# State-space convolution and quantized FFN on 8 cores: coupling matrices in place of a complex root, powers split 16 by 16, weights in halves

## The chip, the cores and the metric

The kernel runs on the 8 cores of one Trainium2 chip. Every core computes 16 of the 128 channels; no data passes between cores. The metric is the device time of the slowest core in microseconds (us). A change of 2% is about what a measurement of this kernel can tell from no change.

## The reference

Cut to what is computed. `x` is 32 x 128 x 2048 (batch, channel, position). The first part is a diagonal state-space layer of 64 complex modes per channel, given as a causal convolution; the second is a feed-forward layer over the 2048 positions with 8-bit style quantization (2048 to 1024 to 2048).

```python
dt = exp(log_dt);  A = -exp(log_A_real) + 1j * A_imag;  dtA = A * dt[:, None]
Ct = C * (exp(dtA) - 1) / A
K  = 2 * einsum('hn,hnl->hl', Ct, exp(dtA[:, :, None] * arange(2048))).real
y  = causal_convolution(x, K) + x * D[:, None]          # by FFT in the reference
y  = y * (arange(2048) < length)
# FFN on the 4096 rows y[b, h, :], in bf16
qg, sg = quant(y * inv_gate);  qu, su = quant(y * inv_up)      # per row: max|.|/127, round, clip
inter  = clip(silu((qg @ w_gate.T) * sg * s_wgate) * ((qu @ w_up.T) * su * s_wup), -10, 10)
qi, si = quant(bf16(inter) * inv_inter)
out    = x + (qi @ w_down.T) * si * s_wdown
```

## The kernel before

All five engines run programs written out by hand, one list per engine, with semaphores between them; the order of the calls at the end of each list is the schedule. An engine that waits holds up all that is behind it in its list. DMAs go out on two queues: the hardware queue of SP (the params, `x_conv`, the tables from `kpad`, residuals, results) and the software queue, whose DMAs GpSimd (POOL) issues: all weights, which are cast from float32 to bfloat16 on the way.

**The opening.** Before any convolution the core makes, for its 16 channels and 64 modes, `zr, zi`: the powers exp(dtA * 2^k). By doubling it grows from them `z_all` (32 powers, steps of one position, on DVE with the upper half on POOL) and `z32` (8 powers in steps of 32 positions, on POOL). Rows 0 to 63 hold real parts and rows 64 to 127 imaginary parts. `g` is the coefficient Ct times 2 * KSCALE and `gz` is g times one power. The kernel uses K on the first 256 positions directly: a small product of TensorE (PE) gives it in `k_ps`, it is split into two float16 parts (`k_st`), written to DRAM (`kpad`) and read back in a Toeplitz layout as `tab_t`. For positions further apart a super block of 256 positions hands a state to the next one: `tab_b` maps 256 inputs to the 64 complex modes, `lam` advances the state by 256 positions, and `tab_c` maps the state to the outputs. The kernel before makes `tab_c` symmetric: it takes the complex square root of `gz` on DVE (with two square roots on ScalarE, ACT), puts it into the factor `es`, and `tab_c` is the product `z_all * es` (`d_products`, `make_d`), in two float16 parts. `tab_b` is then just the transpose of `tab_c` (`turn_b`: 16 transposes on PE, `turned_b`: two copies on ACT).

**The groups.** The 16 channels are four groups of four (g, i or m in the code, CPG = 4). For group g: `high_part`, `low_part` split the input `x_conv` into two float16 parts (ACT, POOL); `states(g)` is the product with `tab_b`; seven states are advanced one by one (`high_states` on ACT, `low_states` on DVE, `double` on PE); `within` and `from_states` write the outputs of one channel into `y_ps`; `y_rows` (ACT) takes them out; `turn_y`, `scaled`, `largest`, `scale`, `rounded_gate`, `rounded_up`, `turn_q` quantize; `gate_up`, `silu`, `weighted`, `up`, `inner` and `down`, `result` are the FFN. The convolution of group g + 2 is woven into the FFN of group g. The first `gate_up(0, 0)` of PE is therefore the end of the opening: from there on PE is busy almost without a gap.

**The inputs.** `load_x(g, c)` loads channel c of group g into one of four slots and waits until `low_part` has read the slot's old content, so the loads of group 2 can go out only after those `low_part` calls of group 1. In SP's list they also stand behind the wait for `k_hi`, `k_lo` and `k_out` (the kernel in DRAM) and behind `load_t(0)`, `load_t(1)`.

**The small rows.** `spread` copies scale rows to all partitions (PE, then ACT).

```python
            sp.wait_ge(k_hi, 1)
            sp.wait_ge(k_lo, 1)
            ...
            load_t(0)
            load_t(1)
            for c in range(CPG):
                load_x(2, c)
```

## Time and profile before

| | |
|---|---|
| median of 3 runs | 220.03 us (216.39 to 232.58) |
| profiled execution | 219.75 us, span of its slowest core (core 0) 218.2 us |
| spans of the 8 cores | 207.6 to 218.2 us |
| PE busy | 178.0 us, 82% of the span |
| DVE, ACT, POOL busy | 142.7, 90.9, 103.7 us |
| software queue (weights) | 12.58 MB written, 37.2% of the 16 DMA engines |
| hardware queue | 15.29 MB, 28.3% |

The profiled execution's own time is 1.5 us above its span. All rows below are of that execution; a row of a timeline gives the start in us from the span's start, the busy time, and in brackets how long the engine had stood idle before it and who ended the wait.

### The profile page before, as it was taken

How to read it: one execution, taken by the hardware profiler on the slowest of the kernel's cores; microseconds unless marked ns; L12 is line 12 of the kernel's file. 1: busy time of each engine (PE TensorE's matmuls, PEld its weight loads, DVE VectorE, ACT ScalarE, POOL GpSimd, SP SyncE). 2: the span in 40 equal slices, each digit the busy share in tenths (PEclk: the TensorE clock that was granted, in tenths of full speed). 3: DMA queues.
4: the chain of work that ended last, by engine and by line, in shares of the span. 5: the costliest groups of instructions: out<-in, count | busy, mean ns of one | idle time of the engine just before them, and what ended most of it. 6: DMA issues, size and time to landing. Idle time of an engine off the chain costs nothing.

```text
span 218.2 us, 3509 instructions; the slowest of 8 cores (207.6 to 218.2 us)
## 1 busy us (share of the span) xinstructions
PE 178.0 (82%) x1319; PEld 103.1 (47%) x1333; DVE 142.7 (65%) x308; ACT 90.9 (42%) x144; POOL 103.7 (48%) x127
## 2 busy tenths in 40 slices
PE   0089996776788716989988699999999999999990
PEld 0033423554547504855646447454764455444450
DVE  6999999993211691064989199924639966348652
ACT  2645434446444135845742836461460343340100
POOL 8899669971940027940387086260000052040771
PEclk9999999799999995899999999999999999999997
DMA  4999999995689997199997025980001398000265
GB/s 88 211 208 196 167 157 164 211 156 100 96 138 188 208 229 160 46 153 161 165 161 134 3 91 198 199 187 5 0 3 39 101 136 285 20 0 0 81 175 131
DMA packets 16742, 28.10 MB, mean 129 GB/s; under 512 B 1740, under 2 KB 6092, under 8 KB 16470
## 3 DMA queue, kind: packets, MB, share of 16 engines
q0 software_dynamic: 5312, 12.58, 37.2%
q1 hardware_dynamic: 11414, 15.29, 28.3%
q8 instruction: 11, 0.18, 0.4%
q14 instruction: 5, 0.04, 0.1%
HBM read 36.24 MB, written 4.22 MB: 185 GB/s over the span
## 4 chain that ended last, share of the span: by engine, by line
PE 48%; DVE 25%; DMA 15%; ACT 5%; issue 4%; SPq 2%; ACTq 0%; DVEq 0%
PE mm_ps L1564 12%; DMA qT<-x_conv 11%; PE y_ps L1564 10%; PE y_ps L1604 5%; PE mm_ps L1604 5%; DMA kpad<-q_gate 4%; PE s_ps L1604 3%; DVE wd L1152 3%; PE y_ps L1492 2%; PE tp_ps L1546 2%; PE y_ps L1505 2%; DVE xs L938 2%; DVE q_gate L1263 2%; PE s_ps L1469 2%; DVE lam L1179 1%
## 5 line engine op out<-in xcount | busy, mean ns | idle before, releaser
L1214 DVE TENSOR_TENSOR xs<-tp_ps,inv_gu 128x1024 f32<-128x1024 bf16 x16 | 18.7, 1218 | 23.4 <-PE tp_ps L1522 23.4
L1564 PE MATMUL y_ps<-wu,qT 128*128 128x512 bf16 x124 | 28.5, 379 | 0.2
L1564 PE MATMUL mm_ps<-wg,qT 128*128 128x512 bf16 x122 | 28.4, 379 | 0.3
L648 POOL TENSOR_SCALAR xs<-xs,rs 128x2048 f32<-128x2048 f32 x4 | 7.9, 1978 | 35.4 <-DVE rs L1230 35.4
L643 POOL TENSOR_TENSOR q_gate<-q_gate,sw_u 128x512 f32<-128x512 f32 x8 | 10.0, 1270 | 24.4 <-ACT q_gate L779 24.4
L513 POOL TENSOR_TENSOR u<-x_stage,u 128x512 f16<-128x512 f32 x8 | 9.5, 1196 | 24.3 <-ACT u L714 24.2
L1564 PEld LDWEIGHTS mm_ps<-wg,qT 128*128 128x128 bf16 x128 | 12.1, 98 | 13.2
L1221 DVE TENSOR_REDUCE amax<-xs 128x1 f32<-128x2048 f32 x8 | 18.2, 2278 | 0.1
L1564 PEld LDWEIGHTS y_ps<-wu,qT 128*128 128x128 bf16 x128 | 11.9, 98 | 12.8
L1619 PE MATMUL tp_ps<-wd,pick 10*128 10x512 f32 x8 | 7.4, 1072 | 11.5 <-DMA wd<-s_down 11.5
L1164 DVE SCALAR_TENSOR_TENSOR xst<-s_ps,sign,xst 128x128 f16<-128x128 f32 x21 | 7.2, 344 | 14.2 <-ACT xst L747 14.2
L755 ACT ACTIVATE y<-y_ps 128x512 bf16<-128x512 f32 x16 | 9.3, 596 | 15.4 <-PE y_ps L1505 15.3
L747 ACT ACTIVATE xst<-s_ps,sign 128x128 f16<-128x128 f32 x21 | 7.7, 366 | 15.7 <-PE s_ps L1469 11.0
L772 ACT ACTIVATE qT<-tp_ps 128x1024 bf16<-128x1024 int16 x12 | 11.6, 1017 | 4.5 <-PE tp_ps L1546 4.5
L761 ACT ACTIVATE xs<-xs,rs 128x2048 f32<-128x2048 f32 x4 | 8.0, 1994 | 9.8 <-DVE rs L1230 9.8
L1604 PE MATMUL mm_ps<-wd,tab_t 128*128 128x512 bf16 (+1 forms) x54 | 11.6, 363 | 0.1
L1469 PEld LDWEIGHTS s_ps<-xst,lam 128*128 128x128 f16 x216 | 7.4, 96 | 8.6 <-issue 7.1
L1492 PE MATMUL y_ps<-u,tab_t 128*128 128x512 f16 x36 | 9.7, 379 | 2.1 <-DVE xs L1250 1.1
L1250 DVE SCALAR_TENSOR_TENSOR xs<-y_ps,sc,q_gate 128x512 bf16<-128x512 f32 x8 | 6.0, 748 | 7.8 <-PE y_ps L1564 7.8
L1604 PE MATMUL y_ps<-wd,tab_t 128*128 128x512 bf16 x47 | 11.0, 379 | 0.1
L714 ACT ACTIVATE u<-x_stage 128x512 f16<-128x512 f32 x8 | 5.0, 640 | 13.5 <-DMA x_stage<-x_conv 13.4
L1469 PE MATMUL s_ps<-xst,lam 128*128 128x32 f16 x216 | 8.2, 176 | 2.5 <-DVE xst L1164 2.5
(262 smaller groups left out, 400.4 us busy)
## 6 DMA issues: line engine op xcount, KB each, us to landing
wg<-w_gate POOLq DMA_DIRECT2D x4, 1024.0 KB, 22.5
wu<-w_up POOLq DMA_DIRECT2D x4, 1024.0 KB, 30.3
wd<-w_down POOLq DMA_DIRECT2D x4, 1024.0 KB, 18.3
x_stage<-x_conv SPq DMA_DIRECT2D x10, 256.0 KB, 6.8
inv_gu<-x_tok SPq DMA_DIRECT2D x2, 1024.0 KB, 10.7
out<-inv_gu SPq DMA_DIRECT2D x7, 256.0 KB, 3.2
qT<-x_conv SPq DMA_DIRECT2D x6, 256.0 KB, 7.9
tab_t<-kpad SPq DMA_DIRECT2D x3, 512.0 KB, 6.9
```

The costliest lines, as they stand in the source:

```text
L513: pool.tensor_tensor(out=u_of[g][:, c, 1, :], in0=x_slots[slot_of(n)], in1=u_of[g][:, c, 0, :], op=ALU.subtract).then_inc(u_lo, 1)
L643: pool.tensor_tensor(out=gate, in0=gate, in1=sw_u[:, part], op=ALU.mult).then_inc(weighed, 1)
L648: pool.tensor_scalar(xs[:, 1, :], xs[:, 1, :], rs[:, 1:2], ROUND, ALU.mult, ALU.add).then_inc(t_ready[1], 1)
L755: act.activation(y[:, :, c, :], y_ps[:, c % 2, :].rearrange("p (i b) -> p i b", b=B), ACT.Copy, scale=1.0 / KSCALE).then_inc(y_ready, 1)
L761: act.activation(xs[:, 0, :], xs[:, 0, :], ACT.Copy, scale=rs[:, 0:1], bias=ROUND).then_inc(t_ready[0], 1)
L772: act.activation(qT[:, n // 2, 8 * (n % 2):8 * (n % 2) + 8, :].rearrange("p k t -> p (k t)"), qT_ps[i][n].bitcast(I16), ACT.Copy).then_inc ...
L1214: last = dve.tensor_tensor(out=xs[:, g, part], in0=tp_ps[:, half, :], in1=inv_gu[:, g, part], op=ALU.mult)
L1221: dve.tensor_reduce(amax[:, g:g + 1], xs[:, g, :], axis=AX.X, op=ALU.max, apply_absolute_value=True).then_inc(amax_ready, 1)
L1469: last = pe.matmul(s_of[g][:, c, B * n + B:B * n + 2 * B], lam_of[g][:, w, c, :, :].rearrange("p f n -> p (f n)"), xst_of[g][:, v, c, B * ...
L1492: pe.matmul(y_ps[:, s, :], tab_t_g[:, c, w, 0:P], u[:, c, v, :], start=(w == 0 and v == 0), stop=False, skip_group_check=True)
L1564: last = pe.matmul(gu_ps[n], qT[:, g, k, :], w[:, k, 512 * half:512 * half + 512], start=(k == 0), stop=(k == NB - 1))
L1604: last = pe.matmul(dn_ps[m][n][:, 0:width], qiT_of[m % 2][:, k, :], wd[:, k, first:first + width], start=(k == 0), stop=(k == KIN - 1))
```

## The change

1. **No root.** `tab_c` is made from the bare powers (`es` starts at one), and `turn_b(g)` is a real product of PE: a coupling matrix `m_of[g]`, made on POOL by `coupling(g)` from `i64` and `g16` (two float16 parts of `gz`, turned into real and imaginary rows by ACT), times `tab_c`. That is 24 matmuls per group in place of 16 transposes, in float32, so `tab_b` is split again: `high_b` on ACT, `low_b` on DVE, where `turned_b` was two plain copies. `turn_b(g)` now also waits for `m_ready`. `m_of[g]` lies in the room of `xst_of[g]`.
2. **16 by 16 powers.** `z_all` holds 16 powers, `es` 16 in steps of 16; both are grown with three multiplications and one addition per level in place of four and two. `z_all` is all on DVE, `es` all on POOL.
3. **Who makes the first tables.** All of `d_of[0]` and `d_of[1]` is now DVE's; POOL made half of the first and a quarter of the second.
4. **Opening reordered.** The scale rows are loaded ahead of `x_conv`; `high_part(0, ...)`, `spread`, `keep_warm`, `turn_b(1)`, `states(1)` and others stand at new places; ACT loads the Silu table right after the sines; on ACT only `high_part(2, 0)` and `(2, 1)` stand ahead of `y_rows(1, 0)`, and `high_c(2)` comes after `y_rows(1, 1)`.
5. **Weights.** `load_w` issues two transfers of half the size. The first three quarters of the gate weights go out at about the old places, the last quarter after `rotation(0)`, and all four of the up weights after `low_part(1, 3)`; before, two of those four went out in the opening.

The diff, cut to its core:

```diff
-LOG_C, NC_E = 5, 32
-LOG_F, NC_F = 3, SUPER // NC_E
+LOG_C, NC_E = 4, 16
+LOG_F, NC_F = 4, SUPER // NC_E
...
             def load_w(g, k):
                 w, src = ((wg, w_gate), (wu, w_up))[g]
-                pool.dma_start(w[:, k:k + 4, :], src[k:k + 4, :, :]...).then_inc(w_in[g], 16)
+                for at in (k, k + 2):
+                    pool.dma_start(w[:, at:at + 2, :], src[at:at + 2, :, :]...).then_inc(w_in[g], 16)
...
+            def coupling(g):
+                if room_before[g] is not None:
+                    pool.wait_ge(conv_done, CPG * (room_before[g] + 1))
+                for v in range(2):
+                    pool.tensor_tensor(
+                        out=m_of[g][:, v, :, :, :].rearrange("p c f n -> p (c f) n"),
+                        in0=i64[:, :].unsqueeze(1).to_broadcast([P, 2 * CPG, MODES]),
+                        in1=g16[:, v, CPG * g:CPG * g + CPG, :]...to_broadcast([P, 2 * CPG, MODES]),
+                        op=ALU.mult).then_inc(m_ready, 1)
...
+            pool.wait_ge(g16_ready, 1)
+            coupling(0)
+            for c in range(CPG):
+                low_part(0, c)
             rotation(0)
+            load_w(0, 12)
+            coupling(1)
             for c in range(CPG):
                 low_part(1, c)
+            load_w(1, 0)
+            load_w(1, 4)
             load_w(1, 8)
             load_w(1, 12)
             make_d(2)
             low_part(2, 0)
             low_c(2)
+            coupling(2)
...
             low_part(3, 1)
             low_c(3)
+            coupling(3)
...
-            def turned_b(g):
+            def high_b(g):
                 for n in range(2):
                     act.wait_ge(bT_done, 2 * g + n + 1)
-                    act.activation(tab_b[:, 2 * n:2 * n + 2, :, :]..., turn_16[g][...], ACT.Copy).then_inc(tb_ready, 1)
+                    act.activation(tab_b[:, 2 * n:2 * n + 2, 0, :], b_ps[g][:, 2 * n:2 * n + 2, :], ACT.Copy).then_inc(tb_hi, 1)
...
+            def low_b(g, n):
+                hs = slice(2 * n, 2 * n + 2)
+                dve.wait_ge(tb_hi, 2 * g + n + 1)
+                dve.tensor_tensor(out=tab_b[:, hs, 1, :], in0=b_ps[g][:, hs, :], in1=tab_b[:, hs, 0, :],
+                                  op=ALU.subtract).then_inc(tb_ready, 1)
...
             low_states(0, 3) ... low_states(1, 6)
             scaled(0, 0); largest(0, 0); scale(0, 0); scaled(0, 1)
+            low_b(2, 0)
+            low_b(2, 1)
             largest(0, 1)
...
                 result(i - 2, 2)
                 if more:
+                    low_b(i + 1, 0)
+                    low_b(i + 1, 1)
                     low_states(i + 1, 0)
                 result(i - 2, 3)
...
             def turn_b(g):
+                pe.wait_ge(m_ready, 2 * g + 2)
...
-                    for w in range(2):
-                        for odd in range(2):
-                            last = pe.transpose(turn_16[g][:, at:at + P], tab_c_of[g][...], ident16[:, :])
+                    for odd in range(2):
+                        for w, v in PARTS:
+                            last = pe.matmul(b_ps[g][:, c, P * odd:P * odd + P], tab_c_of[g][...],
+                                             m_of[g][:, v, c, :, :]..., start=(w == 0 and v == 0), stop=(w == 1))
```

POOL's list from `rotation(0)` to `low_part(2, 0)` and `low_c(2)`. `wu` and `wg` are weights, `lam` is a `rotation`, `wd` is the room in which the first tables lie, and `u` or `wd<-x_stage` or `<-qT` is a `low_part`. Before:

```order
L625 TENSOR_TENSOR lam<-i,lam 128x512 x2
L513 TENSOR_TENSOR wd<-x_stage,wd 128x512 x2
L513 TENSOR_TENSOR wd<-qT,wd 128x512 x2
L482 DMA wu<-w_up 128x4x1024 x2
L612 TENSOR_TENSOR wd<-z_all,es 128x1024 x2
L616 TENSOR_TENSOR wd<-wd 128x1024
L513 TENSOR_TENSOR u<-x_stage,u 128x512
L633 TENSOR_TENSOR tab_c<-wd,tab_c 128x4x256
L513 TENSOR_TENSOR u<-x_stage,u 128x512
L513 TENSOR_TENSOR u<-qT,u 128x512 x2
```

And now (`wd<-i,g` and `xst<-i,g` are `coupling(1)` and `coupling(2)`):

```order
L616 TENSOR_TENSOR lam<-i,lam 128x512 x2
L492 DMA wg<-w_gate 128x2x1024 x2
L587 TENSOR_TENSOR wd<-i,g 128x512 x2
L524 TENSOR_TENSOR wd<-x_stage,wd 128x512 x2
L524 TENSOR_TENSOR wd<-qT,wd 128x512 x2
L492 DMA wu<-w_up 128x2x1024 x8
L603 TENSOR_TENSOR wd<-z_room 128x1024 x2
L607 TENSOR_TENSOR wd<-wd 128x1024
L524 TENSOR_TENSOR u<-x_stage,u 128x512
L624 TENSOR_TENSOR tab_c<-wd,tab_c 128x4x256
L587 TENSOR_TENSOR xst<-i,g 128x512 x2
L524 TENSOR_TENSOR u<-x_stage,u 128x512
```

Eight transfers of up weights stand ahead of the product of group 2 where two of double size stood, and `coupling(2)` stands between `low_c(2)` and the three last `low_part` calls of group 2.

ACT's list around `y_rows(1, ...)` (`y<-y_ps`); `u<-x_stage` and `u<-qT` are `high_part(2, ...)`, `tab_c<-wd` is `high_c(2)`, `tab_b<-mm_ps` the copy out of `turn_b(2)` and `xs<-xs,rs` is `rounded_gate(0)`. Before:

```order
L755 ACTIVATE y<-y_ps 128x16x32
L714 ACTIVATE u<-x_stage 128x512 x2
L714 ACTIVATE u<-qT 128x512
L730 ACTIVATE tab_c<-wd 128x4x256
L755 ACTIVATE y<-y_ps 128x16x32 x2
L714 ACTIVATE u<-qT 128x512
L755 ACTIVATE y<-y_ps 128x16x32
L736 ACTIVATE tab_b<-mm_ps 128x1024 x2
L755 ACTIVATE y<-y_ps 128x16x32
L761 ACTIVATE xs<-xs,rs 128x2048
```

And now:

```order
L734 ACTIVATE wd<-mm_ps,sign 128x4x32 x2
L704 ACTIVATE u<-x_stage 128x512 x2
L742 ACTIVATE y<-y_ps 128x16x32 x2
L718 ACTIVATE tab_c<-wd 128x4x256
L704 ACTIVATE u<-qT 128x512
L748 ACTIVATE xs<-xs,rs 128x2048
L704 ACTIVATE u<-qT 128x512
L742 ACTIVATE y<-y_ps 128x16x32
L724 ACTIVATE tab_b<-mm_ps 128x2x256 x2
L742 ACTIVATE y<-y_ps 128x16x32
```

Two instead of three input channels and no table stand ahead of the first `y_rows` of group 1, and `rounded_gate(0)` stands ahead of the last two of them.

POOL's list at group 3, from the sum of `make_d(3)` on. Before:

```order
L616 TENSOR_TENSOR tab_b<-tab_b,d_last 128x1024
L513 TENSOR_TENSOR u<-x_stage,u 128x512 x2
L633 TENSOR_TENSOR tab_c<-tab_b,tab_c 128x4x256
L513 TENSOR_TENSOR u<-x_stage,u 128x512 x2
L625 TENSOR_TENSOR lam<-i,lam 128x512 x2
L648 TENSOR_SCALAR xs<-xs,rs 128x2048
```

And now:

```order
L607 TENSOR_TENSOR tab_b<-tab_b,d_last 128x1024
L524 TENSOR_TENSOR u<-x_stage,u 128x512 x2
L624 TENSOR_TENSOR tab_c<-tab_b,tab_c 128x4x256
L587 TENSOR_TENSOR xst<-i,g 128x512 x2
L524 TENSOR_TENSOR u<-x_stage,u 128x512 x2
L616 TENSOR_TENSOR lam<-i,lam 128x512 x2
```

`coupling(3)` stands behind `low_c(3)`, ahead of the last two `low_part` calls.

## Rows read from the trace of the kernel before

**Rows 1.** The cores: span and mean granted TensorE clock.
```profile
core 0: 218.2 us, clock 0.969
...
core 4: 207.6 us, clock 0.977
```

**Rows 2.** The chain that ended last, core 0: start, length, what.
```profile
46.54 7.75 DMA kpad<-q_gate
...
57.88 23.42 DMA qT<-x_conv
```

**Rows 3.** PE's timeline, core 0: turn_y(0), convolve(1, 2), gate_up(0, 0).
```profile
72.06 1.07 PE L1522 MATMUL tp_ps<-ident,y 128*128 128x128 bf16 x16 [0.69 <-ACT y L755]
...
83.52 1.44 PE L1492 MATMUL y_ps<-wd,qT 128*128 128x512 f16 x3 [6.44 <-ACT y L755]
...
94.90 1.67 PE L1564 MATMUL mm_ps<-wg,qT 128*128 128x512 bf16 x7
```

**Rows 4.** PE's timeline, core 4: turn_y(0), convolve(1, 2), turn_b(2), gate_up(0, 0).
```profile
71.21 1.07 PE L1522 MATMUL tp_ps<-ident,y 128*128 128x128 bf16 x16 [0.69 <-ACT y L755]
...
75.22 0.81 PE L1492 MATMUL y_ps<-wd,qT 128*128 128x512 f16 x3
...
76.77 1.06 PE L1438 MATMUL mm_ps<-ident,tab_c 128*128 128x128 f16 x16
...
83.85 1.89 PE L1564 MATMUL mm_ps<-wg,qT 128*128 128x512 bf16 x8
```

**Rows 5.** PE's timeline, core 2: convolve(1, 2), gate_up(0, 0).
```profile
81.04 0.81 PE L1492 MATMUL y_ps<-wd,qT 128*128 128x512 f16 x3 [4.64 <-ACT y L755]
...
91.31 1.02 PE L1564 MATMUL mm_ps<-wg,qT 128*128 128x512 bf16 x4
```

**Rows 6.** Windows, core 2: PE, PEld, DVE, ACT, POOL busy, granted clock, DMA.
```profile
81.00:84.00 3.00, 2.96 (x19) 2.28 (x20) 1.86 (x3) 1.39 (x3) 3.00 (x3) 0.63 0.96 143
```

**Rows 7.** DVE alone in a window (busy, clock, DMA), core 0.
```profile
20.20:30.45 10.25, 9.84 (x37) 1.00 1.05 170
```

**Rows 8.** DVE's timeline, core 0: first table's products, sum, low parts.
```profile
30.45 2.14 DVE L1152 TENSOR_TENSOR wd<-z_all,es 128x512 f32<-128x512 f32 x2
32.63 1.42 DVE L1171 TENSOR_TENSOR wd<-wd 128x512 f32<-128x512 f32 x1
...
38.26 1.99 DVE L1158 TENSOR_TENSOR tab_c<-wd,tab_c 128x512 f16<-128x512 f32 x2
```

**Rows 9.** ACT's timeline, core 0: high_states(0, 0).
```profile
45.08 0.37 ACT L747 ACTIVATE xst<-s_ps,sign 128x128 f16<-128x128 f32 x1 [2.63 <-PE s_ps L1457]
```

**Rows 10.** POOL's timeline, core 0: rotation(0), low_part(1, 3), low_c(2), rotation(2).
```profile
39.66 3.20 POOL L625 TENSOR_TENSOR lam<-i,lam 128x512 f16<-128x512 f16 x2
...
53.53 1.15 POOL L513 TENSOR_TENSOR wd<-qT,wd 128x512 f16<-128x512 f32 x1 [4.42 <-ACT wd L714]
...
82.97 2.12 POOL L633 TENSOR_TENSOR tab_c<-wd,tab_c 128x1024 f16<-128x1024 f32 x1 [4.65 <-ACT tab_c L730]
...
88.38 2.04 POOL L625 TENSOR_TENSOR lam<-i,lam 128x512 f16<-128x512 f16 x2
```

**Rows 11.** The line of load_w, issues in 54 to 60, with their landings, core 0.
```profile
L482 POOL DMA_DIRECT2D wu<-w_up x2: 760/784/808, 54.6 to 55.4; - x2
...
DMA to landing us min/median/max: 16.5/21.1/25.7
```

**Rows 12.** The line of load_wd and its landings, core 0.
```profile
L485 POOL DMA_DIRECT2D wd<-w_down x4: 721/736/768, 90.5 to 94.7; - x4
...
DMA to landing us min/median/max: 11.0/18.3/24.9
```

**Rows 13.** PE's timeline, core 0: down(0, 0), turn_b(3).
```profile
125.87 3.40 PE L1604 MATMUL mm_ps<-wd,tab_t 128*128 128x512 bf16 x15
...
130.83 1.06 PE L1438 MATMUL s_ps<-ident,tab_c 128*128 128x128 f16 x16
```

**Rows 14.** POOL's timeline, core 0: low_c(3).
```profile
128.50 2.13 POOL L633 TENSOR_TENSOR tab_c<-tab_b,tab_c 128x1024 f16<-128x1024 f32 x1
```

407 lines of the change are left out of this document (175 added, 232 removed).

## The prediction

> **What bounds the kernel now.** I read the spans of all cores first, then the chain of waits of the slowest, then PE's timeline, because PE is the engine with the most work and everything after its first `gate_up` follows from when that starts.
>
> The cores run the same program on the same amount of data, yet their spans lie 10.6 us apart [rows 1]. The chain of core 0 shows where: the kernel table goes to DRAM in 7.75 us from 46.54, and the last piece before the FFN is a load of `x_conv` that takes 23.42 us from 57.88 [rows 2]. ACT waits for these loads ahead of `y_rows(1, 0)`, and PE for ACT: 6.44 us before `convolve(1, 2)`, so `gate_up(0, 0)` starts at 94.90 [rows 3]. Core 4 has no such wait. It starts `turn_y(0)` at 71.21, core 0 at 72.06, but `gate_up(0, 0)` at 83.85 [rows 3, 4]. From that start to the end of the span core 0 takes 218.2 - 94.9 = 123.3 us and core 4 takes 207.6 - 83.85 = 123.8. So the time is: start of `turn_y(0)` (call it T), plus T to `gate_up(0, 0)` (22.84 on core 0, 12.64 on core 4), plus 123.3. I price each of these.
>
> **The opening up to T: 2.1 us earlier.** On DVE the stretch from the third growth step to the first table product, 20.20 to 30.45, is full: 37 instructions in 9.84 us [rows 7]. Nearly all is the root and the factor made from it. What stays or comes is the last growth step, about 1.6 us, two masks of 0.75 and a small difference of 0.2; with 0.6 us saved just before it the products start at about 20.2 - 0.6 + 1.6 + 1.5 + 0.2 = 22.9, that is 7.5 us earlier. DVE now makes both halves of the first table: 2 x (2.14 + 1.42) = 7.1 us [rows 8], to 30.0. Low part, fix of the kernel, low part (1.99 for the two [rows 8]) and the kernel's own low part give `k_lo` at 32.7. The kernel table leaves at about 33 in place of 46.5 [rows 2], which is worth nothing for T by itself but a lot below.
>
> Then DVE gives back most of it. It makes the whole table of group 1: by the rate of rows 8 (1.07 us per 512, 1.42 per sum of 512, the larger sum somewhat less than twice that) 2.3 + 2.3 + 2.4 = 7.0 us; and `low_b(0)`, 2 x 1.0 (as the `tab_c` low parts of the same shape [rows 8]). `d_ready` comes at 32.7 + 7.0 + 2.0 = 41.7. On ACT `high_c(1)`, 1.06 us, stands ahead of `high_states(0, 0)`, which so starts at about 43.0, against 45.08 [rows 9]: 2.1 us earlier, though the states themselves are ready near 40. From here to T PE has the same doublings, spreads and convolutions as before; `turn_b(1)` costs eight more matmuls (0.45 us), and the two `low_b(1)` stand between `turn_b(1)` and `states(1)`, which waits for `low_part(1, 3)` (53.53 before [rows 10], about 52.8 now) in either case. I take T = 72.06 - 2.1 = 70.0. Bounds: 0.5 us earlier if `low_part(1, 3)` sets it alone, 4.5 if the order on ACT and DVE costs nothing.
>
> **T to the first gate_up: 19.2 in place of 22.8.** The loads of group 2 now leave SP when `low_part(1, ...)` frees their slots, since the kernel table is out long before: about 41, 42, 47 and 53, where before all left from 55.4 on, behind `tab_t`. Even with the 23.42 us of rows 2 the last lands at 76, and it is needed near T + 9 = 79. The wait for `x_conv` is gone on every core. What is late next is `coupling(2)`. ACT runs `y_rows(1, 1)` after `convolve(1, 1)`, T + 4.2 to T + 4.85, then `high_c(2)`, 1.05, then POOL `low_c(2)`, 2.12 [rows 10], to T + 8.05, then `coupling(2)`. That is two instructions of the form of `rotation`: 3.20 us in one row and 2.04 in another [rows 10]; the first ran beside a busy DVE, the second beside an idle one. DVE is through with `scaled(0, 1)` by T + 8.4 and then waits for `low_b(2)`, so I take 2.04 and get `m_ready` at T + 10.1; with 3.20 it is T + 11.3. The Trainium skill (GPSIMD Engine Reference, specifications) says that GpSimd's ports into the SBUF are shared with VectorE and contended by its two-input instructions; the two rows agree, and by that rule my placement of DVE's idle stretch is what decides between the two values.
>
> PE reaches `turn_b(2)` at T + 5.6 on core 4 (76.77 - 71.21 [rows 4]), so it stands 4.5 us. Core 4 then needs 83.85 - 76.77 = 7.08 us to `gate_up(0, 0)` [rows 4], which holds for PE at full clock. Added to it are eight matmuls, 0.45 (0.89 of spacing for 16 [rows 13]) and what `low_b(2)` and the last `low_part(2, 3)` (at T + 13.6) leave uncovered, about 0.2; the `turn_q` wait of 0.37 is gone. T + 10.1 + 7.4 = T + 17.5. The clock: core 2 had stood 4.64 us, was granted 0.63 of full speed in the next 3 us, and needed 10.27 us from `convolve(1, 2)` to `gate_up` [rows 5, 6] where core 4 needed 8.63 [rows 4]. So a wait of this length costs up to 1.7 us: T + 19.2, `gate_up(0, 0)` at 89.2, 5.7 earlier than core 0 and 5.3 later than core 4. Bounds T + 17.5 (no clock loss) and T + 20.9 (slow coupling, half clock).
>
> **Behind DVE's new wait.** `low_b(2)` holds `largest(0, 1)` until about T + 14; its reduce, `scale` and `rounded_up(0)` end near T + 20, and `turn_q(0, 1)` wants that at T + 23. No cost. If that cover of 3 us were gone, it would stand between the first two `gate_up`.
>
> **Group 3: 2.4 us later.** `turn_b(3)` starts at 130.83, as soon as POOL's `low_c(3)` (128.50 for 2.13) is over [rows 13, 14]. Now `coupling(3)` lies between: 2.04, minus 0.2 of slack, 1.9 of PE idle. Eight matmuls add 0.45. `low_b(3)` after `high_b(3)` is mostly beside the last `down(0, 3)`, 0.1 to 0.3 us shows. Sum 2.4; bounds 1.4 (later waits of PE absorb some) and 3.0 (3.20 for the coupling). In groups 0 and 1 the couplings have cover from POOL's early place. ACT gains 0.8 us per group from copies of half the size, and the Silu table load leaves the FFN; neither ends a wait there, so nothing.
>
> **The weights.** Each of the two late up transfers lands 16.5 and 25.7 us after issue, 71.1 and 81.1 [rows 11], so the queue gives 1 MB per about 10 us beside the `x_conv` loads. Four now go out from about 53: 70, then 8 to 10 us each, the last at 94 to 100. `gate_up(0, 2)` wants them at 89.2 + 9.3 = 98.5. Then come the down weights, issued from T + 16.5 = 86.5: before, the first landed after 11.0 and the last after 24.9 [rows 12], 119.6, where `down(0, 0)` started at 125.87 [rows 13]. Now `down(0, 0)` is at 89.2 + 31 = 120.2. Behind up weights that end at 94 to 96, four more at 6.0 us each (three took 18.1 before, from 101.5 to 119.6 [rows 12]) end at 118 to 120. I take 0 and keep 0 to 4. That the halves move no differently from the wholes I assume: same bytes, same rows. POOL pays at most 0.8 us per issue [rows 12]; eight of them, 6.4 us, delay `make_d(2)` to 66, needed at T + 4.9 = 75.
>
> The Trainium skill (DMA: Bandwidth & Descriptors, Anatomy of one DMA, and Rules for kernel authors) gives a fixed cost of about 2.0 us per such DMA and asks for at least 1 MiB each, which speaks against this change. By it four extra transfers of up weights would bring the last to 102 to 108 and the down weights behind them to 126 or more, and the time to about 223; it lies between the forecast and the second rival.
>
> **The sum**, against the profiled execution's own 219.75 (span 218.2 and 1.5 around it): -2.1 - 3.6 + 2.4 + 0 = -3.3, 216.45. I forecast 216.5. The median of the runs, 220.03, is almost that execution's time. The bounds add up to 219.75 - 4.5 - 5.3 + 1.4 = 211.3 and 219.75 - 0.5 - 1.9 + 3.0 + 4 = 224.3.
>
> **Rivals.**
> - *The coupling is hidden.* If `high_c(2)` and `low_c(2)` get through earlier than ACT's order suggests, or POOL runs the coupling at once, every core behaves as core 4 does now: T + 13.5, `gate_up(0, 0)` at 83.5, and 83.5 + 123.3 + 2.4 + 1.5 = 210.7. For it: the span of core 4 [rows 1]. Against: `high_c(2)` stands behind `y_rows(1, 1)` in one list, which no luck in timing can change. 211 to 213.
> - *The software queue takes the wait's place, and the kernel is slower.* If the up weights need 10 us per MB, as rows 11 show beside other traffic, and the down weights behind them 8, the last lands at 100 + 32 = 132, 11.8 after `down(0, 0)` wants it: 228. For it: 8 MB leave in one stretch where 6 MB left before, with a pause. Against: `x_conv` is out of the way, and the down weights took 6.0 us per MB. It decides from a last landing after 120.2, and over 2% is lost from about 128.
> - *The opening gives nothing.* `low_part(1, 3)` or DVE's longer list holds T at 72, and the rest is as forecast: 218.5.
>
> **How the numbers follow.** Forecast 0.56, coupling hidden 0.18, queue 0.12, no gain in the opening 0.14. A measurement here can tell about 2% from no change, 215.6 and 224.4 around 220.03. Faster than that are the first rival and the lower quarter of the forecast, 0.18 + 0.16 = 0.34; slower is the queue, 0.12 with a little of the rest 0.01; within 2% is 0.53. The range of 8 in 10 goes from 211.0, into the first rival, to 222.0, which leaves out the queue's case and the worst sum of the bounds.
>
> **What would show it.** In the profile after: `kpad` written near 33; `x_conv` absent from the chain; `turn_y(0)` near 70; PE waiting 4 to 5 us for POOL ahead of `turn_b(2)` on all cores, and 2 ahead of `turn_b(3)`; `gate_up(0, 0)` near 89; the spans of the cores within 3 us of each other. I am wrong if PE waits for `wu` or `wd` in `gate_up(0, 2)` or `down(0, 0)`, or if the rest after `gate_up(0, 0)` is not 123.3 + 2.4.

## The result, and the profile after

The changed kernel takes 230.49 us (median of 4 runs, 229.14 to 231.13), the kernel before 219.37 beside it: ratio 1.0574, 95% interval 1.041 to 1.0739. It is slower, and far outside the 211 to 222 us that were forecast. The profiled execution took 230.92 us. Some executions of any of these kernels show one die at a lower clock and take longer; the ratios leave them out, the medians do not.

First the cores, as in [rows 1]: the fastest and the slowest.

```profile
core 2: 217.8 us, clock 0.992
...
core 5: 229.3 us, clock 0.962
```

All eight are slower than the fast cores of before, so what was lost is not lost on single cores only. By the parts of the prediction, on core 5:

| us | before, core 0 | forecast | after, core 5 | off by |
|---|---|---|---|---|
| T, start of `turn_y(0)` | 72.06 | 70.0 | 79.10 | +9.1 |
| T to `gate_up(0, 0)` | 22.84 | 19.2 | 21.1 | +1.9 |
| from there to the end | 123.3 | 125.7 | 129.1 | +3.4 |

**The opening.** DVE's timeline, where [rows 7] and [rows 8] were full of arithmetic: start, length, line, operation, and in brackets the idle time before it and what ended it.

```profile
20.10 0.21 DVE L1012 TENSOR_SCALAR ends<-len_col,ends 128x1 f32<-128x1 int32 x1 [7.76 <-DMA len_col<-lens]
...
26.62 0.36 DVE L1076 TENSOR_SCALAR tab_b<-tab_b 1x16 f32<-1x16 f32 x1 [1.43 <-DMA tab_b<-d_row]
...
30.64 2.65 DVE L1098 TENSOR_TENSOR wd<-z_room 128x512 f32<-128x512 f32 x2
33.32 1.41 DVE L1124 TENSOR_TENSOR wd<-wd 128x512 f32<-128x512 f32 x1
34.66 3.19 DVE L1098 TENSOR_TENSOR wd<-z_room 128x512 f32<-128x512 f32 x2
...
45.53 4.60 DVE L1098 TENSOR_TENSOR wd<-z_room 128x1024 f32<-128x1024 f32 x1
```

DVE stands 7.76 us for four loads of some hundred bytes (`len_col`), and 1.43 for `d_row`. The first table's products start at 30.64, where 22.9 was forecast; two products of 128x512 take 2.65 and then 3.19 us in place of 2.14, and the second product of 128x1024 takes 4.60. In the kernel before, the sum with `len_col` ran at 14.19 without a wait: the loads landed 6.7 us after issue, now 12.3. `high_states(0, 0)` follows at 52.38 ([rows 9]: 45.08).

**The middle.** PE's timeline: `turn_y(0)`, the first piece of `convolve(1, 0)`, `turn_b(2)`; compare [rows 3, 4].

```profile
79.10 1.87 PE L1478 MATMUL tp_ps<-ident,y 128*128 128x128 bf16 x16
...
80.76 1.49 PE L1448 MATMUL y_ps<-wd,qT 128*128 128x512 f16 x3
...
90.71 2.72 PE L1389 MATMUL mm_ps<-xst,tab_c 128*128 128x128 f16 x24 [4.37 <-POOL xst L587]
```

The wait for `x_conv` is gone, and PE stands 4.37 us for POOL's coupling, as forecast. But on this core it is at half clock already at T (window and its length, busy time and count of PE, PEld, DVE, ACT and POOL, granted clock, DMA share and GB/s):

```profile
79.10:82.10 3.00, 3.00 (x27) 2.17 (x24) 2.29 (x3) 1.41 (x3) 1.16 (x1) 0.50 1.07 183
90.70:93.70 3.00, 2.99 (x26) 2.72 (x27) 0.69 (x1) 0.83 (x2) 3.00 (x3) 0.50 1.08 186
```

The second of these is on every core, in the stretch around `turn_b(2)`. The first is not: in the 2 us from T the granted clock is 0.50 to 0.57 on cores 1, 5 and 7, where T to `gate_up(0, 0)` is 20.8 to 21.4 us, and 1.00 on the other five, where it is 18.6 to 20.0.

**Group 3.** PE: `down(0, 0)`, `turn_b(3)`, `states(3)` ([rows 13] has the first two).

```profile
131.23 3.62 PE L1560 MATMUL mm_ps<-wd,tab_t 128*128 128x512 bf16 x16
...
138.35 1.50 PE L1389 MATMUL s_ps<-xst,tab_c 128*128 128x128 f16 x24 [1.77 <-POOL xst L587]
...
143.75 4.10 PE L1413 MATMUL s_ps<-u,tab_b 128*128 128x224 f16 x24 [2.18 <-DVE tab_b L1118]
```

DVE: the reduce of `largest(2, 0)`, the first product of `result(0, 2)`, `low_b(3)`.

```profile
138.37 2.27 DVE L1167 TENSOR_REDUCE amax<-xs 128x1 f32<-128x2048 f32 x1
...
140.95 0.74 DVE L1242 SCALAR_TENSOR_TENSOR y_ps<-y_ps,sc_i,sw_d 128x512 f32<-128x512 f32 x1
...
142.33 1.28 DVE L1118 TENSOR_TENSOR tab_b<-s_ps,tab_b 128x512 f16<-128x512 f32 x2
```

The 1.77 us for the coupling are there; after them come 2.18 us for `low_b(3)`, which DVE can't start before its reduce and `result(0, 2)` are over, and then `states(3)` takes 4.10 us where before it took 2.49 (core 2 has the same 2.18 and keeps its clock: 2.46). From `down(0, 0)` to `gate_up(1, 0)` it is 16.5 us; before it was 10.2.

### The profile page after: what moved, and what is told of

It reads as the page before. It is cut to its first block, busy times and chain, and to the rows that moved or that the text cites. A ratio compares the mean times of both kernels' runs of the same rounds, so it can differ in the third digit from the quotient of the medians.

```text
span 229.3 us, 3549 instructions; the slowest of 8 cores (217.8 to 229.3 us)
## 1 busy us (share of the span) xinstructions
PE 183.1 (80%) x1359; PEld 107.0 (47%) x1359; DVE 142.1 (62%) x273; ACT 86.4 (38%) x151; POOL 110.5 (48%) x131
## 4 chain that ended last, share of the span: by engine, by line
PE 53%; DVE 21%; DMA 7%; ACT 6%; issue 5%; SPq 4%; POOL 2%; DVEq 0%; ACTq 0%; POOLq 0%
PE mm_ps L1520 11%; PE y_ps L1520 10%; DMA tab_b<-d_row 7%; DVE wd L1098 5%; PE y_ps L1448 4%; PE y_ps L1560 3%; PE mm_ps L1560 3%; PE s_ps L1413 3%; PE y_ps L1461 3%; DVE xs L1160 3%; PE s_ps L1560 3%; PE tp_ps L1581 3%; PE s_ps L1425 2%; PE tp_ps L1502 2%; SPq L428 2%
## 5 line engine op out<-in xcount | busy, mean ns | idle before, releaser
L1520 PE MATMUL y_ps<-wu,qT 128*128 128x512 bf16 x128 | 29.2, 379 | 0.0
L1520 PE MATMUL mm_ps<-wg,qT 128*128 128x512 bf16 x128 | 29.1, 379 | 0.0
L1160 DVE TENSOR_TENSOR xs<-tp_ps,inv_gu 128x1024 f32<-128x1024 bf16 x16 | 18.6, 1216 | 12.5 <-PE tp_ps L1478 12.4
L524 POOL TENSOR_TENSOR u<-x_stage,u 128x512 f16<-128x512 f32 x8 | 10.0, 1265 | 13.1 <-ACT u L704 13.1
L1389 PE MATMUL mm_ps<-xst,tab_c 128*128 128x128 f16 x48 | 5.5, 310 | 11.7 <-DVE tab_c L1104 7.3
L759 ACT ACTIVATE qT<-tp_ps 128x1024 bf16<-128x1024 int16 x12 | 11.6, 1018 | 4.5 <-PE tp_ps L1502 4.5
L1413 PE MATMUL s_ps<-u,tab_b 128*128 128x224 f16 x72 | 10.5, 322 | 3.3 <-DVE tab_b L1118 2.2
L1098 DVE TENSOR_TENSOR wd<-z_room 128x512 f32<-128x512 f32 (+1 forms) x6 | 12.2, 2053 | 0.0
L1560 PE MATMUL mm_ps<-wd,tab_t 128*128 128x512 bf16 (+1 forms) x56 | 12.1, 364 | 0.0
L1413 PEld LDWEIGHTS s_ps<-u,tab_b 128*128 128x128 f16 x72 | 8.5, 121 | 5.4 <-DVE tab_b L1118 2.6
## 6 DMA issues: line engine op xcount, KB each, us to landing
wd<-w_down POOLq DMA_DIRECT2D x4, 1024.0 KB, 20.3
tab_t<-kpad SPq DMA_DIRECT2D x3, 512.0 KB, 11.5
```

The costliest lines, as they stand in the source:

```text
L524: pool.tensor_tensor(out=u_of[g][:, c, 1, :], in0=x_slots[slot_of(n)], in1=u_of[g][:, c, 0, :], op=ALU.subtract).then_inc(u_lo, 1)
L759: act.activation(qT[:, n // 2, 8 * (n % 2):8 * (n % 2) + 8, :].rearrange("p k t -> p (k t)"), qT_ps[i][n].bitcast(I16), ACT.Copy).then_inc ...
L1098: last = dve.tensor_tensor(out=to, in0=z_all[:, f, hs, :].unsqueeze(2).to_broadcast([P, m, NC_F, NC_E]), in1=es[:, f, hs, :].unsqueeze(3). ...
L1160: last = dve.tensor_tensor(out=xs[:, g, part], in0=tp_ps[:, half, :], in1=inv_gu[:, g, part], op=ALU.mult)
L1413: last = pe.matmul(s_of[g][:, c, 0:SCOLS].rearrange("p (k b) -> p k b", b=B), tab_b[:, c, w, P * odd:P * odd + P], blocks(u_of[g][:, c, v, ...
L1520: last = pe.matmul(gu_ps[n], qT[:, g, k, :], w[:, k, 512 * half:512 * half + 512], start=(k == 0), stop=(k == NB - 1))
```

## The experiments

Eighteen kernels ran. The ratios are against the kernel before, on the same chip. In the group of e13 to e16 that kernel took 228.9 us, in all others 218.1 to 218.7. Those four ratios can't be set beside the others. e9 and e10 carry the four moves of e7 and the SP order of e5 as well, e11 is e9 with one move more, and e13 to e15 carry the four moves of e7.

| run | us | ratio (95%) |
|---|---|---|
| e1 waits late | 223.4 | 1.023 (1.018 to 1.029) |
| e2 wholes | 227.25 | 1.044 (1.038 to 1.049) |
| e3 before + halves | 212.6 | 0.974 (0.969 to 0.978) |
| e4 coupling first | 226.88 | 1.041 (1.037 to 1.045) |
| e5 rows behind | 225.79 | 1.034 (1.028 to 1.040) |
| e6 low_b first | 228.07 | 1.045 (1.037 to 1.052) |
| e7 four moves | 217.82 | 0.997 (0.994 to 1.001) |
| e8 e7, wholes | 215.34 | 0.985 (0.980 to 0.991) |
| e9 weights early, wholes | 220.12 | 1.014 (1.008 to 1.020) |
| e10 e9, halves | 219.49 | 1.004 (1.000 to 1.008) |
| e11 e9, states first | 220.16 | 1.011 (1.003 to 1.019) |
| e12 POOL waits | 230.42 | none (2 runs) |
| e13 weights between, wholes | 222.82 | 0.974 (0.970 to 0.978) |
| e14 e13, halves | 220.1 | 0.961 (0.957 to 0.965) |
| e15 e13, rows behind | 223.93 | 0.975 (0.968 to 0.981) |
| e16 before, rows ahead | 216.51 | 0.946 (0.943 to 0.950) |
| e17 before, x_conv first | 211.73 | 0.969 (0.962 to 0.977) |
| e18 e17, halves | 211.45 | 0.968 (0.962 to 0.974) |

### The opening: which waits, and what makes them

**e1**: the waits for small loads leave DVE's path.

```
-            dve.wait_ge(len_in, 16 * CPG)
-            ... ends[:, 0:1] = len_col + ends[:, 1:2]
-            dve.wait_ge(drow_in, 16)
-            ... drow scaled
-            dve.wait_ge(inv_in, 16 * 8)      # and both masks
+            # the scaling before the add to k_ps; the rest behind k_lo
```

> The changed kernel with its three waits for small loads taken off DVE's path to the first table: the sum with len_col and the two masks (with their waits for len_col and the inv rows) stand behind k_lo, the scaling of d_row just before the add that uses it. Theory A (the opening is late because DVE waits 7.76 us for len_col and 1.43 us for d_row): zr starts near 14.3 in place of 20.2, the first table products near 21, k_lo near 34, turn_y(0) 7 to 9 us earlier on the slowest core; with the rest as it is, 222 to 224 us. Rival B (DVE beside GpSimd is what makes the opening long, and something else is late next): zr is early, but turn_y(0) gains under 3 us: 227 to 230.

T comes at 69.1 to 70.9 us on all cores (after: 71.8 to 79.2), and the time falls to 223.4. Theory A. PE's rows of core 4, for the same three places as above:

```profile
70.64 1.05 PE L1477 MATMUL tp_ps<-ident,y 128*128 128x128 bf16 x16
...
80.72 2.72 PE L1388 MATMUL mm_ps<-xst,tab_c 128*128 128x128 f16 x24 [4.38 <-POOL xst L587]
...
90.41 1.89 PE L1519 MATMUL mm_ps<-wg,qT 128*128 128x512 bf16 x8
```

`turn_b(2)` starts at T + 10.08, `gate_up(0, 0)` at T + 19.8. So the changed kernel has about the forecast T once these waits are gone. PE's clock is full behind T on this core (1.00 in the 3 us from 70.6) and on six others, which are at T + 19.5 to 20.0; core 6 is again at 0.50, and at T + 21.2. The low clock behind T is thus worth about 1.4 us, most of the 1.9 in the table's second line, but the waits in the opening are not shown to be its cause: five cores had the waits without it, and one has it without the waits.

**e5** and **e16** take SP's order alone, in both directions: the changed kernel with the rows of the scales behind the `x_conv` loads (shown), and the kernel before with them ahead.

```
 sp.dma_start(par, params)
-for src, n in ((s_gate, 2), ...): sp.dma_start(rows_t ...)
 for c in range(CPG): load_x(0, c)
+for src, n in ((s_gate, 2), ...): sp.dma_start(rows_t ...)
```

> The changed kernel with the rows of the scales issued behind the first x_conv loads on SP, as in the kernel before. Theory A (what stands ahead of the small loads on SP's queue decides when they land): len_col lands within 8 us of its issue, DVE waits under 2 us for it, and turn_y(0) comes 4 to 7 us earlier: 224 to 227. Rival B (the place of the weight transfers on GpSimd's queue does it, a second one behind the first in the kernel before, now four selects and a product later): DVE's wait stays at 6 us or more and the time within 1 us of 230.5.

> The kernel before with the rows of the scales ahead of the first x_conv loads on SP, and nothing else. Theory A (this order alone makes the small loads late): DVE waits 4 us or more for len_col, turn_y(0) is 3 to 6 us later and the time 2 to 5 us longer. Rival B (it takes the weights' new place on GpSimd's queue too): DVE's wait is under 2 us and the time within 1 us of the kernel before.

In e5 `len_col` lands after 7.8 us, DVE waits 1.3 to 3.2 (after: 3.8 to 8.1), T is 71.1 to 74.1, 225.8 us: theory A, though on four cores the wait stays above the 2 us it named. In e16 the reordering alone brings the wait into the kernel before (core 1):

```profile
19.42 0.21 DVE L1012 TENSOR_SCALAR ends<-len_col,ends 128x1 f32<-128x1 int32 x1 [6.11 <-DMA len_col<-lens]
```

`len_col` lands after 11.6 us there, and T goes from about 72 to between 75.2 and 77.9. So four small transfers put ahead of the 1 MB of `x_conv` make what stands behind that megabyte some 5 us later. Nothing else of the change is needed for it. e16's theory A was right on the wait and wrong in its sum: the kernel is 5.4% faster than the kernel before. On every core its `gate_up(0, 0)` comes 12.6 to 13.4 us behind T, which is the place that the section on `x_conv` below looks at. Most of the 5.4% is the 228.9 us of that chip; against the 218 to 219 us of the others, 216.5 would be about 1%.

**e12** asks whether POOL slows DVE down: POOL waits for DVE's `k_lo` ahead of its coupling.

```
             pool.wait_ge(g16_ready, 1)
+            pool.wait_ge(k_lo, 1)
             coupling(0)
```

> The changed kernel in which GpSimd starts coupling(0) and the low parts only after k_lo. One look, for the duration of DVE's first table products. Theory A (DVE's two-input instructions of fp32 slow down beside GpSimd's): the two products of 128x512 take 2.1 us a pair in both halves, in place of 2.65 and 3.19, their sums 1.1 in place of 1.41 and 1.53, the low parts of tab_c 1.0 in place of 1.64 and 1.44, so k_lo comes 3 us earlier than 42.8. The time itself is longer, since the work of GpSimd starts later: 232 to 240. Rival B (the layout of es and z_room in the changed kernel makes the products slower): the durations stay.

DVE's rows on core 7, which answer to those of the changed kernel above, and one of POOL's, its `rotation(0)`:

```profile
30.12 1.72 DVE L1099 TENSOR_TENSOR wd<-z_room 128x512 f32<-128x512 f32 x2 [0.53 <-POOL z_room L567]
...
32.79 1.81 DVE L1099 TENSOR_TENSOR wd<-z_room 128x512 f32<-128x512 f32 x2
...
36.97 1.20 DVE L1099 TENSOR_TENSOR wd<-z_room 128x1024 f32<-128x1024 f32 x1
...
44.15 1.46 DVE L1099 TENSOR_TENSOR wd<-z_room 128x1024 f32<-128x1024 f32 x1
...
50.91 6.04 DVE L1149 TENSOR_TENSOR wd<-i,lam 128x512 f16<-128x512 f16 x2
```

```profile
44.48 4.00 POOL L616 TENSOR_TENSOR lam<-i,lam 128x512 f16<-128x512 f16 x2
```

The pairs take 1.72 and 1.81 us in place of 2.65 and 3.19. Even that is not DVE alone, as POOL is in three two-input instructions of its own (lines 578 to 580) until 33.45; on core 5, where POOL is through at 31.70, the second pair takes 1.28:

```profile
33.50 1.28 DVE L1099 TENSOR_TENSOR wd<-z_room 128x512 f32<-128x512 f32 x2
```

The two products of 1024 take 1.20 and 1.46 us in place of 1.72 and 4.60. Both have POOL beside them, but both start first, 0.2 and 0.3 us ahead of POOL's next instruction; behind the second, POOL's two fp16 products take 4.00 us in place of the 2.04 of [rows 10]. `k_lo` is made at 37.0, not 42.8. Theory A on the durations; its 232 to 240 us were too much, the time is that of the changed kernel. The 6.04 us are DVE's `rotation(1)`, two fp16 products which take 1.28 when POOL is idle; POOL's coupling and low parts now run beside them. In the changed kernel POOL's own rows tell the same:

```profile
44.76 2.05 POOL L587 TENSOR_TENSOR wd<-i,g 128x512 f16<-128x512 f16 x2
46.77 2.27 POOL L524 TENSOR_TENSOR wd<-x_stage,wd 128x512 f16<-128x512 f32 x2
55.90 1.16 POOL L524 TENSOR_TENSOR wd<-qT,wd 128x512 f16<-128x512 f32 x1 [6.87 <-ACT wd L704]
```

POOL works until 49.04 and then stands idle. DVE's product starts at 45.53 and ends at 50.13, 1.1 us behind POOL's end, and 1.20 us is what such a product took in e12 when it came first. It made no headway while POOL was in two-input instructions. The Trainium skill (SBUF — State Buffer, SBUF: two separate sides) says that the port pair these two share is an exclusive lock, not a bandwidth split, and that whichever starts first has it for the whole instruction; the rows of both kernels agree, the 4.60 and the 6.04 with POOL first, the 4.00 with DVE first.

### The couplings and low_b

**e4**: coupling ahead of `low_c`, in groups 2 and 3. **e6**: `low_b(3)` ahead of `result(0, 2)`.

```
-            low_c(2)
             coupling(2)
+            low_c(2)
...
-                result(i - 2, 2)
                 if more:
                     low_b(i + 1, 0)
                     low_b(i + 1, 1)
+                result(i - 2, 2)
```

> The changed kernel with coupling(2) ahead of low_c(2) and coupling(3) ahead of low_c(3) on GpSimd: both wait for the same convolutions as high_c on ACT and can run beside it. Theory A (the couplings are the wait ahead of turn_b): PE's wait ahead of turn_b(2) falls from 4.4 to about 2.4 us, that ahead of turn_b(3) from 1.8 to under 0.5; with the clock that comes back 3 to 5 us faster, 226 to 227.5. Rival B (states(3) waits for DVE's low_b(3) anyway, and low_c is only slower beside it): turn_b(3) is earlier, states(3) not, and under 2.5 us are gained, all of it in group 2.

> The changed kernel with low_b(3) ahead of result(0, 2) on DVE. Theory A (states(3) waits for low_b(3), which stands behind the reduce and result(0, 2)): low_b(3) starts 1.3 us earlier, the wait of 2.18 us ahead of states(3) falls under 1 us, and the time from the first gate_up to the end by 1 to 2.5 us, more if the clock stays up in states(3): 228 to 229.5. Rival B (the reduce of largest(2, 0) alone holds low_b(3)): under 0.7 us.

e4 cuts T to `gate_up(0, 0)` to 15.0 to 18.5 us, 16.7 on four cores (after: 18.6 to 21.4). In group 2 that is theory A: PE's wait ahead of `turn_b(2)` falls from 4.38 to 2.30, since the coupling fills time in which POOL waited for `high_c(2)`. In group 3 it gives nothing, less than either theory had: POOL comes there straight from `low_part(3, 1)`, with `high_c(3)` long done, and does both instructions one behind the other in either order (2.03 and 2.12 us), so that PE waits 1.69 us for `low_c(3)` where it waited 1.77 for the coupling. e6 starts `low_b(3)` at 140.31, which is 2.6 us behind the start of `turn_b(3)` where it was 4.0:

```profile
137.71 1.50 PE L1390 MATMUL s_ps<-xst,tab_c 128*128 128x128 f16 x24 [1.78 <-POOL xst L587]
...
141.72 2.46 PE L1414 MATMUL s_ps<-u,tab_b 128*128 128x224 f16 x24 [0.79 <-DVE tab_b L1118]
```

The wait is 0.79 us and `states(3)` is back at 2.46. The stretch from `gate_up(0, 0)` to the end is 125.9 to 126.9 us on all cores, against 127.4 to 129.4, and close to the 125.7 that I had forecast. Both halves of the loss, 1.4 of wait and 1.6 of clock, hung on where `low_b(3)` stands in DVE's list. Theory A, and more than it asked for.

### All four moves, and the queue behind them

**e7**: e1, e4 and e6 together, and on ACT `high_c(2)` ahead of `y_rows(1, 0)` and `y_rows(1, 1)`. **e8**: the same in transfers of 1 MB. **e2**: the changed kernel with 1 MB alone.

```
+            high_c(2)
             y_rows(1, 0)
             y_rows(1, 1)
-            high_c(2)
```

> The changed kernel with gate and up weights in 8 transfers of 1 MB again, at the same places. Theory A (the transfers of half the size delay the small loads behind them): len_col lands within 8 us of its issue, DVE waits under 2 us for it, and the time falls by 5 to 7 us, to 224 to 226. Rival B (the order of the small loads on SP's queue, rows of the scales ahead of x_conv, does it): DVE's wait stays at 6 to 8 us and the time within 1 us of 230.5.

> The changed kernel with four moves together: the waits for the small loads off DVE's path, couplings 2 and 3 ahead of low_c, low_b(3) ahead of result(0, 2), and high_c(2) ahead of y_rows(1, 0) on ACT. Theory A (those four waits are all that the change loses): turn_y(0) near 70.5, gate_up(0, 0) 15 us behind it, 124 from there: 210 to 213, under the kernel before and about the time of that kernel with the transfers of half the size. Rival B (something else is late next, weights or the loads of x_conv of group 2): 214 to 219.

> The four moves together, with gate and up weights in 8 transfers of 1 MB. Theory A (halves let the loads of x_conv of group 2 and the up weights land sooner, as in the kernel before, where they gave 2.6 per cent): 2 to 5 us slower than with the halves, with a wait for x_conv or wu in the chain. Rival B (in the changed kernel the x_conv loads leave 10 us earlier, so the size means nothing): within 1 us of the kernel with the halves.

In e7 `gate_up(0, 0)` comes 14.3 to 15.4 us after T, at 83.4 to 87.0, about where the fast cores of before have it. Then a new wait appears. The chain of core 7, and behind it PE's `down(0, 0)`:

```profile
88.92 32.05 DMA wd<-w_down
```

```profile
121.02 3.60 PE L1560 MATMUL mm_ps<-wd,tab_t 128*128 128x512 bf16 x8 [2.71 <-DMA wd<-w_down]
```

The last down transfer takes 32 us behind eight up transfers that left at 57 to 62, and PE waits 1.6 to 2.7 us for it on seven cores. That is e7's rival B, and the second rival of the prediction: once the path ahead of it is short, the queue decides. ACT also waits up to 6.9 us there for the zero rows of `kpad`, another small transfer behind `x_conv`, and that stands in core 7's chain. e8 is 2.5 us faster than e7, where neither of its theories had the wholes ahead. e2 leaves DVE's wait for `len_col` at 8.05 us: the size has no part in that. This is rival B; that e2 is still 3 us under the 230.5 it named is not resolved, as the intervals of the two ratios overlap.

In **e9** and **e10**, e8 and e7 get SP's order of e5 and six of the eight megabytes of weights in the first 15 us, as the kernel before has it; **e11** is e9 with `high_states(0, 0)` ahead of `high_c(1)`. The added early issues (the late ones of the same calls go):

```
             load_w(0, 8)
+            load_w(0, 12)
+            load_w(1, 0)
+            load_w(1, 4)
```

> The four moves, the rows of the scales behind the first x_conv loads on SP, and six of the eight weight transfers of 1 MB issued in the first 15 us, as in the kernel before (the run with the four moves issues three and sends five from 35 us on). Theory A (down(0, 0) waits for wd because 4.5 MB of up and gate weights leave late, ahead of it on the same queue): the wait of PE ahead of down(0, 0) is gone, gate_up(0, 0) at 82 to 86 and 124 from there: 207 to 211.5. Rival B (the early megabytes delay the small loads and the zero rows of kpad again, and high_c0 waits for these): turn_y(0) at 72 or later, 213 to 216.

> The same with transfers of half the size, 12 early and 4 late. Theory A (size means little once the order on the queues is mended): within 1 us of the same with wholes. Rival B (the halves delay what is issued on the hardware queue, as the 2.5 us between the two kernels with four moves suggest): 2 to 3 us slower. Rival C (halves give way to the x_conv loads of group 2, as in the kernel before): 2 us faster.

> The kernel with wholes and early weights, and high_states(0, 0) ahead of high_c(1) on ACT. Theory A (the order on ACT costs the first step of the chain): DVE's low_states(0, 0) still stands behind its whole list of group 1, so T gains at most the 1.06 us of high_c(1): 0 to 1 us. Rival B (DVE's list alone sets it): nothing.

The wait for `wd` is gone, and the kernel table pays (chain of e9, core 1):

```profile
35.75 17.57 DMA kpad<-q_gate
```

These 16 KB leave at 35.75, while the early megabytes are still on their way, and take 17.57 us; in the changed kernel the same two writes took 1.6, in the kernel before 7.75 [rows 2]. T is 70.8 to 77.3, and PE waits 1.3 to 4.9 us for `tab_t` on six cores. So e9 is rival B in its mechanism, and slower than the 213 to 216 us that it named. e10, in halves, is within 1 us of it (its theory A), and e11 changes nothing. **e13, e14, e15** put two megabytes in between, near 41 us; e15 has SP's order of e5.

```
-            for c in range(CPG):
-                low_part(1, c)
+            low_part(1, 0)
+            low_part(1, 1)
             load_w(1, 0)
             load_w(1, 4)
+            low_part(1, 2)
+            low_part(1, 3)
```

> The four moves, wholes, and two of the four up transfers issued between the low parts of group 1, near 41 us, behind the write of the kernel table, in place of 56.6. Theory A (place on the queue decides): the last up transfer lands by 85, the last down transfer by 112, no wait for wd, the kernel table still leaves in under 4 us; gate_up(0, 0) at 82 to 86, 208 to 212. Rival B (two more megabytes beside the loads of tab_t and x_conv make these late): a wait for tab_t or x_conv in the chain, 213 to 217.

> The same in transfers of half the size. Theory A (place decides, not size): within 1 us of e13. Rival B (halves cost what they seemed to with the four moves): 2 to 3 us slower than e13.

> e13 with the rows of the scales behind the first x_conv loads on SP. Theory A (the zero rows of kpad then land earlier and high_c0 doesn't wait for them, about 6 us in the four moves): turn_b(0) and T 1 to 3 us earlier on the cores that are late, 207 to 211. Rival B (with the waits off DVE's path the order means nothing): within 1 us of e13.

Now it is `x_conv` again (chain of e13, core 5):

```profile
56.59 24.51 DMA x_stage<-x_conv
```

So e13 is rival B in its mechanism, and 6 us slower than its range. Cores 1 and 3 have no wait for `x_conv`, but PE waits 4 to 5 us for `tab_t` ahead of T. e14 is 2.7 us faster than e13, which neither of its theories had, and e15 is about 1 us slower than e13: the wait for the zero rows of `kpad`, 8.3 us on ACT in e13, is gone and gives nothing. Wherever I put the weights in the changed kernel, the transfer behind them was late. The ratios of the three look good only because the kernel before took 228.9 us on that chip.

### What made x_conv late in the kernel before

**e3**: the kernel before with nothing but halves.

> The kernel before with gate and up weights in 16 transfers of half the size, and nothing else. Theory A (the halves delay small loads): len_col comes late here too and the kernel loses 3 to 7 us. Rival B (size of the transfers means nothing, as the prediction assumed): within 1 us of the kernel before, 219 to 220.

Neither theory foresaw 0.974. T is the same (72.2 to 72.9), but `gate_up(0, 0)` comes 12.6 to 12.9 us behind it on every core: the wait of [rows 3] is gone. The times of issue tell why. In the kernel before, on core 0, POOL issues the last two up transfers at

```profile
54.63 1.56 POOL L482 DMA_DIRECT2D wu<-w_up  x2
```

and SP the `x_conv` loads of group 2 behind them:

```profile
55.37 2.46 SPq L380 DMA_DIRECT2D x_stage<-x_conv  x2
57.88 1.96 SPq L380 DMA_DIRECT2D qT<-x_conv  x2
```

They take 19 to 23 us. The other cores of the same execution already tell which order matters. Core 4, the fastest, issues them the other way round:

```profile
54.34 1.46 SPq L380 DMA_DIRECT2D x_stage<-x_conv  x2
```

```profile
54.69 1.56 POOL L482 DMA_DIRECT2D wu<-w_up  x2
```

Its four loads take 7 to 14 us. So it is on cores 3 and 6, which are 0.7 and 1.3 us ahead and, like core 4, have `gate_up(0, 0)` 12.6 to 12.9 us behind T. The five cores on which the first up transfer leaves first have it 15.9 to 22.8 us behind T. In e3 (core 4) the first of the loads leaves at 53.94, ahead of the halves at 55.72, and they take 11 to 16. In e16 they leave ahead on all cores, by 1 to 4 us, and take 7 on core 1 (57.66, up transfers at 60.40) and up to 19 where the lead is smallest. **e17** makes only this difference, **e18** adds halves.

```
-            load_w(1, 8)
-            load_w(1, 12)
             make_d(2)
+            load_w(1, 8)
+            load_w(1, 12)
```

> The kernel before with its last two up transfers of 1 MB issued behind make_d(2) on GpSimd, 6 us later, so that the x_conv loads of group 2 leave first; nothing else. Theory A (x_conv is late because it leaves behind the up transfers): those loads take under 10 us, ACT waits for none of them after T, gate_up(0, 0) comes 12.6 us behind turn_y(0) on every core, near 85, and the time is 85 + 123.5 + 1.5 = 209 to 211. Rival B (four loads of tab_t and the kernel table are what holds them): x_conv still takes over 15 us and the time stays. Rival C (the later up transfers or the down transfers behind them become the wait): the wait for x_conv is gone, but PE waits for wu or wd and the time is 213 or more.

> The same with gate and up weights in transfers of half the size. Theory A (halves helped only by letting x_conv through): within 1 us of e17. Rival B (halves have a cost of their own where nothing waits behind them): 1 to 3 us slower than e17.

In e17, core 2, SP issues the first two of these loads at

```profile
55.35 1.48 SPq L380 DMA_DIRECT2D x_stage<-x_conv  x2
```

POOL the up transfers at

```profile
61.44 1.56 POOL L482 DMA_DIRECT2D wu<-w_up  x2
```

and the loads into `x_stage` land after

```profile
DMA to landing us min/median/max: 8.1/8.3/8.5
```

The loads leave at the same time as before and land in 8.1 to 8.5 us; on all cores the four take 6.8 to 14 us, the longest where the last of them leave within 2 us of the up transfers. `gate_up(0, 0)` is at 84.0 to 85.6 on all cores, the spans lie 2.7 us apart instead of 10.6, and the kernel takes 211.73 us. Theory A, 0.7 us above the range it named, and e18's theory A too, with 211.45 in halves. These and e3 are the best versions of the study, some 3% under the kernel before and 8% under the changed one; their intervals overlap, so I don't rank them.

On the halves themselves: they are faster in two pairs (before and e3, e13 and e14), within 1 us in e9 and e10 and in e17 and e18, and slower in e7 against e8 (between e2 and the changed kernel the intervals overlap). In the two faster pairs the `x_conv` loads leave behind up transfers or within 3 us of them. Why they lose in e7 against e8 stays open.

## Why the prediction was wrong

- **The opening, -2.1 us; it was +7.0.** The step that failed is "the products start at about 20.2 - 0.6 + 1.6 + 1.5 + 0.2 = 22.9". It takes over 20.2 from the kernel before and prices DVE's instructions alone. The diff moves four issues on SP ahead of the `x_conv` loads, and DVE's list has waits on what is queued behind those; I never priced that move. It is 5.9 us (`zr`, right behind the sum with `len_col`, at 20.23 in place of 14.3) and 1.4 for `d_row` on core 5; the first was 3.8 to 8.1 us of wait by core. e1 and e16 show it, once by taking it out of the changed kernel and once by putting it into the kernel before.
- **DVE's rates.** The products were priced by [rows 8], which ran beside POOL's half of the same table, and the new ones run beside its coupling, low parts and rotation. From the first product to `d_ready` I forecast 41.7 - 22.9 = 18.8 us; it was 51.4 - 30.6 = 20.8. The single rates were off by more, 4.60 for 2.3. That the T of e1, 69.1 to 70.9, agrees with 70.0 is in part luck. On its core 4 the products start at 20.3, 2.6 us ahead of the 22.9, since `zr` comes 1.9 us earlier than before and the masks stand further back. From there to `d_ready` it takes 23.0 us, not 18.8, of which 3.7 are the masks, the sum with `len_col` and `d_row`, which e1 put there.
- **T to `gate_up(0, 0)`.** Right in mechanism and close in size: `x_conv` is out of the chain, PE's wait is 4.37 for 4.5, `turn_b(2)` at T + 10.08 in e1 for T + 10.1. The 1.9 us too many on core 5 are mostly a half clock right behind T, for which the sum had no term. It hits three of the eight cores, and one in e1; what decides which stays open. On the five others it was 18.6 to 20.0 for 19.2.
- **Behind DVE's wait for `low_b(2)`: no cost.** Held. In e1 `rounded_up(0)` ends at 90.26 and `turn_q(0, 1)` starts at 94.99.
- **Group 3, +2.4; it was +5.8.** The coupling's 1.9 were 1.77. The failed step is "`low_b(3)` after `high_b(3)` is mostly beside the last `down(0, 3)`, 0.1 to 0.3 us shows". I asked whether PE had work beside it, and not what DVE was doing: a reduce of 2.27 and two products stand ahead of it. It cost 2.2 us of wait on every core (2.5 and 2.6 on two) and, on all but core 2, 1.6 of clock, and e6 got 3 us of that back.
- **The weights, 0.** Held at the forecast times: in e1 `gate_up(0, 0)` comes at 88.8 to 92.1, around the forecast 89.2, and PE waits for no weights. With the path shortened further in e7, to 83.4 to 87.0, the second rival's wait came, at 1.6 to 2.7 us. That this rival's 228 lies nearest to the measured 230.5 is chance: no wait for `wu` or `wd` stands in the changed kernel. "That the halves move no differently from the wholes" was wrong on the kernel before (e3) and in e7 against e8, with opposite signs, and right in e17 and e18. By the rule on size from the Trainium skill that the prediction cites (DMA: Bandwidth & Descriptors, Rules for kernel authors) e18 would be slower than e17; 0.968 and 0.969 don't show it, and the measurement decides.
- **The signs I had named.** `kpad` was written at 42.8, not 33; `turn_y(0)` at 79, not 70; `gate_up(0, 0)` at 100, not 89; the rest 129.1, not 125.7. The cores lie 11.5 us apart, not 3: the wait for `len_col` varies by core (3.8 on the fastest, 7.8 and 8.1 on the two slowest), and so does the clock. Two signs held: `x_conv` is out of the chain, and PE waits 4.4 us for POOL ahead of `turn_b(2)` on all cores. All the late ones but the last point at the opening.

The gain that was forecast for the middle is real. The change removes the wait for `x_conv`, 10 us on the slowest core, and e17 gets the same by issuing two transfers later.

## What to carry to other kernels

When a diff moves a DMA issue, list every wait that hangs on a transfer behind it, small ones above all, and price those waits before the arithmetic. For each load on the path compare its time of issue with that of the large transfers of other queues, and let it leave first; in e17 and e18, where they do leave first, the size of the transfers made no difference. And when an instruction is put into an engine's list, ask what that engine is doing when the operands come, not only whether the one that waits has work.
